# The query blocks of the scores: from one GpSimd product to four ScalarE copies, in a delta-rule and expert kernel on eight cores

## The chip, the cores and the metric

The kernel runs on the 8 cores of one Trainium2 chip. Each core has five engines with a queue of instructions each: TensorE (PE; its weight loads are shown as PEld), VectorE (DVE), ScalarE (ACT), GpSimd (POOL) and SyncE (SP), which here issues the transfers. An engine works through its queue in order, and the engines wait for each other by semaphores. The metric is the device time of the slowest core in microseconds (us), lower is better. The eight cores exchange nothing: each works on two of the sixteen sequences.

## The reference

The input is 16 sequences of 512 tokens with 128 features, in float32. A layer norm, an attention block of 16 heads with 8 features each, a residual, a second layer norm, a block of experts and a second residual follow each other. The attention is a delta rule that goes through a sequence in chunks:

```
for each chunk:                       # K, Q, V, B of one head; B = eta * K
    T     = tril(B @ K.T, -1)
    U     = inv(I + T) @ (V - B @ W)
    W_new = W + K.T @ U               # state
    W_avg = coef1*W_avg + coef2*W + K.T @ (U * w_i)
    O     = Q @ W_avg * a + Q @ W * c + T_mat * (Q @ K.T) @ U
x = x + rmsnorm(O) @ Wout + bout
x = x + sum over the 2 best of 8 experts of w * down(silu(gate(x)) * up(x)) + shared expert
```

`Q @ K.T`, taken for each head alone, are the scores that the change is about.

## The kernel before

A core cuts its two sequences into four quarters of 256 tokens (128 of each sequence). A quarter has two halves, j = 0 and 1, and each half is worked on as four blocks of 32 tokens. Features lie on the 128 partitions, so a block of `K` or `Q` is 128 rows by 32 tokens, and the rows of a head are 8 neighbours.

The work of a quarter has the following items. `prep` projects the normalised input to K, Q, V and eta on PE, ACT copies the results out, DVE adds the taps of a short convolution (`conv`) and scales K and Q to length one (`units`). `cross` on POOL (L1368) makes the products for the matrices T, PE sums them (`gram`, L597), ACT copies them to the tile `G`, and `solve` on DVE (L1145 and L1147, 15 pairs of instructions) solves the triangular systems. `u` and `w` are the recurrence: PE makes new values in the bank `ps_a` (L621, L627), ACT copies them to the tile `Uh` (L910), PE updates the state (L636), DVE copies it out as `Wm` (L1165). `S` (L610) makes the scores, `O` (L671) the outputs; `osum`, `onorm`, `oT`, `xout` finish the attention. `ln2` and `xn2` normalise its result: DVE makes the tile `x2n` (L1056), PE turns it, ACT copies it as `x2T_high` (L947). Then the 16 units of the experts run as `ffn`: PE makes gate and up (L554 to L556, three matmuls each), ACT takes the silu of the gate (L966), DVE multiplies it with up into `hid` (L1268), PE makes the down products and ACT weighs them into `wsum` (L961). While quarters 0 to 2 run, three banks take turns for the expert units.

The scores of a half are four matmuls of 128 by 128. Each pairs `KX`, one block of K with the heads laid out in four groups and zeros elsewhere, with `QX`, one block of Q in four copies, each masked to one head in four. `KX` is made by ACT in `blocks` (L891, four copies of 32 partitions), `QX` by POOL in its own `blocks` (L1376, one product of Q and the mask `headmask` over 128 by 512). `S` on PE waits for both, by the semaphores `blocks_sb` and `q_blocks`. `KX` and `QX` have two buffers each, one for each half.

The order of the work is written out by hand: `PLACES` gives each item of each quarter a place on a line of about 660, and each engine's queue holds its own part of the items in that order. `blocks` stands at the places 126, 127, 262, 268, 296, 381, 470 and 558 (two for each quarter); so the engines' queues hold KX and QX of one half at the same place of the line, whatever time the engines come there. Which place comes ahead of another says nothing of when the engine has time: ACT came to the first two at 54.1 us, POOL at 34.4 us. The quarters overlap: while the blocks of quarter 1 are made, the attention of quarter 0 ends, its `x2n` is made and its experts begin, and the preparation of quarter 2 runs. PE has extra matmuls without a use (`warm`, L768) at places where it would wait, for its clock.

Of the kernel before, what the change touches and what calls it, by code (L numbers as in the profile page):

```python
# [70 lines left out]
def done(n):  # L71

    return n + (1 + PRIMED)
# [198 lines left out]
def delta_rule_moe_block(nc, x, consts, split, weights, out):  # L272
    with ExitStack() as ctx:
# [528 lines left out]
        def _(act):  # L802
# [81 lines left out]
            def blocks(n, u, j):  # L884


                act.wait_ge(units, done(n.at(2, 1)))
                act.wait_ge(s_ps, done(n.at(NJ, j - 2)))
                for h in range(4):
                    r = slice(32 * h, 32 * h + 32)  # L890
                    ins = act.copy(KX[r, j % 2, :, h, :], K[r, u, j, :].rearrange("p (q t) -> p q t", q=NQ))  # L891
                ins.then_inc(blocks_sb, 1)

            def keys(n, v):

                act.wait_ge(z_ps, done(n.at(PACK * NJ, -PACK * NJ - 1)))
                act.wait_ge(w_ps, done(n.at(LINKS * NJ, -LINKS * NJ - 1)))
                for q in range(NQ):
                    r = slice(CT * q, CT * (q + 1))
                    ins = act.copy(KTb[r, v, :, q, :], ps_prep[r, 0:FREE].rearrange("p (j d) -> p j d", j=NJ))  # L900
                return ins
# [66 lines left out]
            def body(m, sm, item):  # L968
                kind, j, u = item[0], item[1], sm % 2
                if kind == "split":  # L970
                    split(j)
                elif kind == "ln1":
                    root(m, var_ready, rstd[:, sm], std_ready)
                elif kind == "ln2":
                    root(m, var2_ready, rstd2[:, :], std2_ready)
                elif kind == "prep":
                    prep(m, u, j)
                elif kind == "conv":
                    square(m, u, j)
                elif kind == "silu":  # L980
                    silu_v(m, u)
                elif kind == "inverse":
                    widen(m)
                elif kind == "blocks":
                    blocks(m, u, j)
                elif kind == "u":
                    new_values(m, j, item[2])
                elif kind == "O":
                    outputs(m, j)
                elif kind == "osquare":  # L990
                    square_o(m)
                elif kind == "osum":
                    root_o(m)
                elif kind == "oT":
                    turn_o(m)
                elif kind == "ffn":
                    ffn(m, j)
# [322 lines left out]
        @block.gpsimd  # L1320
        def _(pool):
            prime(pool, "pool")

            pool.memset(KX[:, :, :, :, :], 0.0)
            pool.memset(Uh[:, :, :], 0.0)
            pool.memset(KTb[:, :, :, :, :], 0.0).then_inc(wiped, 1)
            pool.wait_ge(weight_in, 32)
            pool.wait_ge(const_in, 16)
            prep_chain = Chain(pool, p_prep, 2)
            ffn_chain = Chain(pool, p_ffn, 4 * NJ)  # L1330

            def bias(n, s):

                pool.wait_ge(x_in[min(s, 1)], 16)
                pool.tensor_tensor(xb[:, s], xin[:, s], over(bout, 1, NJ), ALU.add).then_inc(xb_ready, 1)

            def mix(n, u):

                pool.wait_ge(prep_act, emptied(n, 4))
                pool.wait_ge(units, done(n.at(2, 0)))  # L1340

                pool.wait_ge(u_ps, done(n.at(LINKS * NJ, -LINKS * NJ - 1)))
                prep_chain.start(n)
                plain(pool)
                prep_chain.link(pool.tensor_scalar(beta[:, u], beta[:, u], -0.5, -0.5, ALU.mult, ALU.add))  # L1345
                prep_chain.step(pool.tensor_tensor(by_chunk(X[:, u, 1]), by_chunk(K[:, u]), of_chunks(beta[:, u]), ALU.mult))

            def mix_values(n, u):

                pool.wait_ge(v_silu, done(n.at(1)))  # L1350
                pool.wait_ge(u_ps, done(n.at(LINKS * NJ, -LINKS * NJ - 1)))
                prep_chain.start(n, 1)
                prep_chain.wait()
                pool.tensor_tensor(by_chunk(X[:, u, 0]), of_chunks(cv[:, u, 2]), of_chunks(beta[:, u]), ALU.mult).then_inc(v_mixed, 1)

            def of_chunks(ap):
                return ap.rearrange("p b (c t) -> p c b t", t=CT)

            def cross(n, u, s):

                if s == 0:
                    pool.wait_ge(solved, done(n.at(1, -2)))
                    prep_chain.start(n, 2)
                    prep_chain.wait()
                Kc = K[:, u].rearrange("p j (c t) -> p (j c) t", t=SUB)
                Bc = X[:, u, 1].rearrange("p j (c t) -> p (j c) t", t=SUB)
                m = SRC - s
                pool.tensor_tensor(G[:, u, OFF[s]:OFF[s] + NCH * m].rearrange("p (c t) -> p c t", c=NCH),  # L1368
                                   Bc[:, :, s + 1:], over(Kc[:, :, s], 2, m), ALU.mult).then_inc(gram_done, 1)

            def blocks(n, u, j):


                pool.wait_ge(units, done(n.at(2, 1)))
                pool.wait_ge(s_ps, done(n.at(NJ, j - 2)))
                pool.tensor_tensor(QX[:, j % 2], over(Q[:, u, j, :].rearrange("p (q t) -> p q t", q=NQ), 2, 4),  # L1376
                                   over(headmask.rearrange("p (h t) -> p h t", h=4), 1, NQ), ALU.mult).then_inc(q_blocks, 1)

            def stage(n, u, rs, j):


                pool.wait_ge(o_ps, done(n.at(NJ, j - 2)))
                s = j % 2
                if rs == 0 and j == 0:
                    pool.wait_ge(coef_in, 16)
                pool.wait_ge(units, done(n.at(2, 1)))
                c = PACK * (NJ * rs + j)
                in_chunks = lambda ap: ap.rearrange("p (h b) t -> p h b t", h=PACK)
                pool.tensor_tensor(in_chunks(QZ[:, s]), in_chunks(Q[:, u, j, :].rearrange("p (q t) -> p q t", q=NQ)),
                                   over(neg_inv_tri[:, c:c + PACK, :], 2, GB), ALU.mult).then_inc(q_staged, 1)  # L1390

            def usum(n, s, j):


                pool.wait_ge(u_sb, done(n.at(LINKS * NJ, LINKS * j + LINKS - 1)))
                if s - 1 in BY_DMA:
                    pool.wait_ge(u_out[j % 2], landed(n, j - 2))
                elif s:
                    pool.wait_ge(ux_repeated, spread_before(s - 1, j) + 1)
                if s == 0 and j == 0:  # L1400
                    pool.wait_ge(coef_in, 16)
                pool.wait_ge(z_ps, done(n.at(PACK * NJ, PACK * j - 1)))
                pool.tensor_tensor(UF[:, j % 2, :], Uh[:, 0, :], Uh[:, 1, :], ALU.add).then_inc(u_summed, 1)  # L1403
                pool.wait_ge(u_summed, done(n.at(2 * NJ, 2 * j)))
                pool.tensor_tensor(UZ[:, :], UF[:, j % 2, :], tri_before[:, NJ * s + j:NJ * s + j + 1].to_broadcast([P, P]), ALU.mult).then_inc(u_summed, 1)

            def body(m, sm, item):
                kind, j, u = item[0], item[1], sm % 2
                if kind == "bias":
                    bias(m, sm)  # L1410
                elif kind == "split" and j:

                    pool.wait_ge(w_high_in, 1 + j)
                    cols = SPLIT_COLS[j]
                    pool.tensor_tensor(w_low[:, cols], whole[:, cols], w_high[:, cols], ALU.subtract).then_inc(experts_split, 1)
                elif kind == "mix":
                    mix(m, u)
                elif kind == "values":
                    mix_values(m, u)
                elif kind == "cross":  # L1420
                    cross(m, u, j)
                elif kind == "blocks":
                    blocks(m, u, j)
                elif kind == "stage":
                    stage(m, u, sm, j)
                elif kind == "usum":
                    usum(m, sm, j)
                elif kind == "ffn" and FFN[j][0] == "down" and FFN[j][1] % 3 == 2 and m.c < STEPS - 1:
                    combine(pool, ffn_chain, m, u, FFN[j][1] // 3)

            steps(body)


# [70 lines left out]
```

## Time and profile before

| what | value |
|---|---|
| median of 3 runs (lowest to highest) | 246.57 us (245.85 to 251.37) |
| profiled execution | 246.5 us |
| its span on the slowest core, core 2 | 244.7 us |
| spans of the eight cores | 241.8 to 244.7 us |
| granted TensorE clock, mean of each core | 0.986 to 0.993 |
| PE busy | 206.2 us (84%) |
| DVE busy | 165.6 us (68%) |
| ACT busy | 141.2 us (58%), 362 instructions |
| POOL busy | 89.6 us (37%), 150 instructions |
| the eight products for QX on POOL | 1.26 to 1.29 us each |

The span goes from the first instruction to the last on that core; the time of the execution is 1.8 us more. The busy shares are means over the whole span. Between 100 and 200 us PE is close to 90% busy or more, and in the first hundred the engines wait for each other more often; so what a microsecond on ACT is worth differs from place to place, and has to be read from what is queued around it.

### The profile page before, as it was taken

How to read it: one execution, taken by the hardware profiler on the slowest of the kernel's cores; microseconds unless marked ns; L12 is line 12 of the kernel's file. 1: busy time of each engine (PE TensorE's matmuls, PEld its weight loads, DVE VectorE, ACT ScalarE, POOL GpSimd, SP SyncE). 2: the span in 40 equal slices, each digit the busy share in tenths (PEclk: the TensorE clock that was granted, in tenths of full speed). 3: DMA queues.
4: the chain of work that ended last, by engine and by line, in shares of the span. 5: the costliest groups of instructions: out<-in, count | busy, mean ns of one | idle time of the engine just before them, and what ended most of it. 6: DMA issues, size and time to landing. Idle time of an engine off the chain costs nothing.

```text
span 244.7 us, 6605 instructions; the slowest of 8 cores (241.8 to 244.7 us)
## 1 busy us (share of the span) xinstructions
PE 206.2 (84%) x2468; PEld 162.0 (66%) x2468; DVE 165.6 (68%) x461; ACT 141.2 (58%) x362; POOL 89.6 (37%) x150
## 2 busy tenths in 40 slices
PE   0298766798778896999999998999899999979891
PEld 0266524575345552788987686789678899859891
DVE  4346749897699967698998677899546471316533
ACT  2277244565456855985696573558676437375342
POOL 5133690008600397771000899610039401450000
PEclk9999998899999999999999999999999999999997
DMA  5994000000000000110200011020000000000000
GB/s 102 294 321 192 0 3 0 0 0 4 0 4 0 3 3 0 25 36 3 54 3 0 3 36 25 27 51 0 3 4 3 25 0 4 0 24 0 1 3 21
DMA packets 6720, 7.81 MB, mean 32 GB/s; under 512 B 2592, under 2 KB 5792, under 8 KB 6432
## 3 DMA queue, kind: packets, MB, share of 16 engines
q1 hardware_dynamic: 6688, 7.38, 11.0%
q8 instruction: 20, 0.33, 0.6%
q14 instruction: 12, 0.10, 0.1%
HBM read 6.07 MB, written 1.31 MB: 30 GB/s over the span
## 4 chain that ended last, share of the span: by engine, by line
PE 52%; DVE 18%; ACT 10%; issue 8%; DMA 5%; POOL 5%; SPq 2%; ACTq 0%; DVEq 0%; POOLq 0%
PE ps_f L554 6%; DVE tmp L1145 5%; PE ps_f L768 4%; DVE X L1147 4%; PE ps_f L555 4%; PE ps_f L556 4%; PE ps_f L758 4%; PE ps_f L754 3%; POOL G L1368 3%; PE ps_prep L597 3%; PE ps_a L627 3%; DMA c_all<-in_consts 3%; PE ps_b L610 2%; DVE cv L1094 2%; PE ps_w L636 2%
## 5 line engine op out<-in xcount | busy, mean ns | idle before, releaser
L554 PE MATMUL ps_f<-x2T_high,w_low 128*128 128x256 f32 (+1 forms) x106 | 34.8, 328 | 1.4 <-issue 1.4
L1145 DVE TENSOR_TENSOR tmp<-G,X 128x480 f32<-128x480 f32 (+14 forms) x60 | 29.4, 490 | 5.9 <-POOL G L1368 3.8
L555 PE MATMUL ps_f<-x2T_low,w_high 128*128 128x256 f32 (+1 forms) x106 | 29.8, 281 | 0.0
L556 PE MATMUL ps_f<-x2T_high,w_high 128*128 128x256 f32 (+1 forms) x106 | 29.7, 280 | 0.0
L1268 DVE TENSOR_TENSOR hid<-silu,ps_f 128x256 f32<-128x256 f32 x51 | 21.1, 418 | 11.5 <-ACT silu L966 8.9
L966 ACT ACTIVATE silu<-ps_f 128x256 f32<-128x256 f32 x51 | 19.4, 383 | 16.4 <-PE ps_f L556 15.6
L768 PE MATMUL ps_f<-c_all 128*128 128x256 f32 x104 | 28.5, 413 | 0.0
L1147 DVE TENSOR_TENSOR X<-X,tmp 128x480 f32<-128x480 f32 (+14 forms) x60 | 26.0, 433 | 1.4
L1368 POOL TENSOR_TENSOR G<-X,K 128x240 f32<-128x240 f32 (+14 forms) x60 | 24.8, 449 | 0.6
L1403 POOL TENSOR_TENSOR UF<-Uh 128x128 f32<-128x128 f32 x8 | 4.5, 561 | 52.3 <-ACT Uh L910 52.3
L554 PEld LDWEIGHTS ps_f<-x2T_high,w_low 128*128 128x128 f32 (+1 forms) x106 | 19.5, 184 | 5.7 <-issue 4.0
L768 PEld LDWEIGHTS ps_f<-c_all 128*128 128x128 f32 x104 | 20.6, 209 | 4.0 <-issue 1.4
L961 ACT ACTIVATE wsum<-ps_f,mixw 128x128 f32<-128x128 f32 x63 | 18.2, 369 | 8.5 <-PE ps_f L758 7.8
L1094 DVE SCALAR_TENSOR_TENSOR cv<-pre,w_all,cv 128x256 f32<-128x256 f32 x36 | 17.7, 493 | 4.0 <-ACT pre L841 3.1
L555 PEld LDWEIGHTS ps_f<-x2T_low,w_high 128*128 128x128 f32 (+1 forms) x106 | 19.7, 185 | 0.6 <-issue 0.6
L597 PE MATMUL ps_prep<-G,c_all 128*128 128x480 f32 x32 | 16.6, 600 | 3.9 <-ACT G L857 3.4
L556 PEld LDWEIGHTS ps_f<-x2T_high,w_high 128*128 128x128 f32 (+1 forms) x106 | 19.7, 185 | 0.1
L1345 POOL TENSOR_SCALAR beta<-beta 128x256 f32<-128x256 f32 x4 | 1.8, 453 | 43.8 <-DVE K L1125 43.7
L1165 DVE TENSOR_TENSOR Wm<-ps_w,c_all 128x256 f32<-128x256 f32 x31 | 13.0, 420 | 6.3 <-PE ps_w L636 6.3
L910 ACT ACTIVATE Uh<-ps_a,c_all 64x128 f32<-64x128 f32 x32 | 11.5, 360 | 10.0 <-PE ps_a L627 9.1
L758 PE MATMUL ps_f<-w_all,hid 64*128 64x128 f32 x112 | 16.2, 284 | 0.0
L754 PE MATMUL ps_f<-w_all,hid 128*128 128x128 f32 x112 | 15.7, 282 | 0.0
(194 smaller groups left out, 472.7 us busy)
## 6 DMA issues: line engine op xcount, KB each, us to landing
whole<-in_split SPq DMA_DIRECT2D x1, 1925.0 KB, 12.6
w_all<-in_weights SPq DMA_DIRECT2D x1, 1216.0 KB, 16.2
UX<-u_rows SPq DMA_DIRECT2D x16, 64.0 KB, 2.3
c_all<-in_consts SPq DMA_DIRECT2D x1, 516.0 KB, 13.6
u_rows<-KTb SPq DMA_DIRECT2D x2, 256.0 KB, 15.5
out_y<-x SPq DMA_DIRECT2D x4, 128.0 KB, 1.9
xin<-in_x SPq DMA_DIRECT2D x1, 384.0 KB, 14.5
c_all<-in_consts SPq DMA_DIRECT2D x1, 339.0 KB, 6.9
```

What stands on the lines that cost most here:

```text
L554: pe.matmul(o, lhs[1], rhs[0], start=True, stop=False)
L555: pe.matmul(o, lhs[0], rhs[1], start=False, stop=False)
L556: return pe.matmul(o, lhs[0], rhs[0], start=False, stop=True)
L597: mm = pe.matmul(ps_prep[:, 0:GCOLS], blockones, G[:, v, r * GCOLS:(r + 1) * GCOLS], start=True, stop=True)
L754: pe.matmul(bank[:, e * D:(e + 1) * D], hid[:, PAIRS * part + e, cols], wdown[:, PAIRS * part + e, :], start=e == 0, stop=False, skip_grou ...
L758: mm = pe.matmul(bank[:, e * D:(e + 1) * D], hid[r, E + e, cols], wdown[r, E + PAIRS * part + e, :], start=False, stop=e == PAIRS - 1, ski ...
L768: pe.matmul(ps_f[0][:, 0:2 * P], ident, c_all[:, 0:2 * P], start=True, stop=True)
L1094: ins = dve.scalar_tensor_tensor(out=cv[:, u, x_], in0=pre[:, u, x_, :, j:j + TOK], scalar=convw[:, x_, j:j + 1], in1=cv[:, u, x_], op0=AL ...
L1145: solve_chain.step(dve.tensor_tensor(tmp[:, :, :, 0:m], over(Ts, 1, 2), over(Xu[:, :, :, s], 3, m), ALU.mult))
L1147: ins = dve.tensor_tensor(Xu[:, :, :, s + 1:], Xu[:, :, :, s + 1:], tmp[:, :, :, 0:m], ALU.add)
L1268: dve.tensor_tensor(hid[:, k, :], silu[:, k % 2, :], bank[:, 0:FREE], ALU.mult).then_inc(ffn_dve, 1)
L1368: pool.tensor_tensor(G[:, u, OFF[s]:OFF[s] + NCH * m].rearrange("p (c t) -> p c t", c=NCH), Bc[:, :, s + 1:], over(Kc[:, :, s], 2, m), ALU ...
```

## The change

The eight products on POOL go. After its four copies for KX, ACT makes the query block of the same half by four more instructions: each takes the block of Q (128 partitions by 128 columns), scales it by one column of the mask (one value for each partition) and writes one of the four places in QX. The semaphore `q_blocks` is counted up by ACT then. No place in the order is moved.

```diff
+            def query_blocks(n, u, j):
+
+                act.wait_ge(units, done(n.at(2, 1)))
+                act.wait_ge(s_ps, done(n.at(NJ, j - 2)))
+                for h in range(4):
+                    ins = act.activation(QX[:, j % 2, :, h, :], Q[:, u, j, :].rearrange("p (q t) -> p q t", q=NQ), ACT.Copy,
+                                         scale=headmask[:, CT * h:CT * h + 1])
+                ins.then_inc(q_blocks, 1)
...
                 elif kind == "blocks":
                     blocks(m, u, j)
+                    query_blocks(m, u, j)
...
-            def blocks(n, u, j):
-
-
-                pool.wait_ge(units, done(n.at(2, 1)))
-                pool.wait_ge(s_ps, done(n.at(NJ, j - 2)))
-                pool.tensor_tensor(QX[:, j % 2], over(Q[:, u, j, :].rearrange("p (q t) -> p q t", q=NQ), 2, 4),
-                                   over(headmask.rearrange("p (h t) -> p h t", h=4), 1, NQ), ALU.mult).then_inc(q_blocks, 1)
...
-                elif kind == "blocks":
-                    blocks(m, u, j)
```

Lines of ACT behind the new function stand 9 higher in the changed kernel, lines of DVE 10 higher. On ACT, in quarter 0, both halves stand together, right ahead of the first copy of the recurrence, `Uh`. Before:

```order
L880 ACTIVATE sq<-norm,c_all 128x2x64 x4
L891 COPY KX<-K 32x4x32 x8
L910 ACTIVATE Uh<-ps_a,c_all 64x128 x2
L874 ACT_TABLE_LOAD
L874 ACTIVATE cv<-cv 128x256
```

With the change:

```order
L880 ACTIVATE sq<-norm,c_all 128x2x64 x4
L891 COPY KX<-K 32x4x32 x4
L899 ACTIVATE QX<-Q,c_all 128x4x32 x4
L891 COPY KX<-K 32x4x32 x4
L899 ACTIVATE QX<-Q,c_all 128x4x32 x4
L919 ACTIVATE Uh<-ps_a,c_all 64x128 x2
L874 ACT_TABLE_LOAD
L874 ACTIVATE cv<-cv 128x256
```

Eight new instructions stand ahead of `Uh`. The two halves of quarter 1 stand on ACT between `oT` and `x2T_high` of quarter 0; with the change:

```order
L941 COPY oT<-ps_b 128x256
L891 COPY KX<-K 32x4x32 x4
L899 ACTIVATE QX<-Q,c_all 128x4x32 x4
L919 ACTIVATE Uh<-ps_a,c_all 64x128
L857 COPY G<-ps_prep 128x480
L863 ACTIVATE rstd<-rstd,eps 128x2
L891 COPY KX<-K 32x4x32 x4
L899 ACTIVATE QX<-Q,c_all 128x4x32 x4
L857 COPY G<-ps_prep 128x480
L956 CAST x2T_high<-ps_f 128x256
```

The two rows of QX are new there, and the others are those of before. On POOL, at the end of quarter 0's `cross`, the piece of before is

```order
L1368 TENSOR_TENSOR G<-X,K 128x32
L1368 TENSOR_TENSOR G<-X,K 128x16
L1389 TENSOR_TENSOR QZ<-Q,c_all 128x128
L1376 TENSOR_TENSOR QX<-Q,c_all 128x512 x2
L1389 TENSOR_TENSOR QZ<-Q,c_all 128x128
L1345 TENSOR_SCALAR beta<-beta 128x256
```

and with the change the row of QX (two products) is gone and the two of QZ (`stage`, another product with Q) follow each other.

## Rows read from the trace of the kernel before

**Rows 1.** Chain that ended last, shares of the span by engine.
```profile
PE 52%; DVE 18%; ACT 10%; issue 8%; DMA 5%; POOL 5%; SPq 2%; ACTq 0%; DVEq 0%; POOLq 0%
```

**Rows 2.** Instructions of two lines: count, ns minimum/median/maximum, first and last start, form.
```profile
L1376 POOL TENSOR_TENSOR QX<-Q,c_all x8: 1255/1272/1285, 34.4 to 189.8; 128x512 f32<-128x512 f32 x8
...
L880 ACT ACTIVATE sq<-norm,c_all x16: 386/387/402, 23.4 to 132.9; 128x128 f32<-128x128 f32 x16
```

**Rows 3.** Timeline, 33.9 to 41.2: start us, length us, what, [idle before <- who ended it].
```profile
33.98 0.41 POOL L1389 TENSOR_TENSOR QZ<-Q,c_all 128x128 f32<-128x128 f32 x1
34.06 3.66 DVE L1145 TENSOR_TENSOR tmp<-G,X 128x480 f32<-128x480 f32 x1 [3.82 <-POOL G L1368]
34.35 2.48 POOL L1376 TENSOR_TENSOR QX<-Q,c_all 128x512 f32<-128x512 f32 x2
...
36.79 0.41 POOL L1389 TENSOR_TENSOR QZ<-Q,c_all 128x128 f32<-128x128 f32 x1
...
37.75 0.66 DVE L1147 TENSOR_TENSOR X<-X,tmp 128x480 f32<-128x480 f32 x1
...
39.67 0.38 ACT L828 ACTIVATE xT_high<-ps_prep 128x256 fp32r<-128x256 f32 x1 [0.53 <-PE ps_prep L576]
...
40.90 0.41 DVE L1086 TENSOR_TENSOR xT_low<-ps_prep,xT_high 128x256 fp32r<-128x256 f32 x1
```

**Rows 4.** Timeline of ACT around quarter 0's blocks.
```profile
52.89 1.28 ACT L880 ACTIVATE sq<-norm,c_all 128x128 f32<-128x128 f32 x4 [2.07 <-DVE norm L1113]
54.07 2.45 ACT L891 COPY KX<-K 32x128 f32<-32x128 f32 x8
...
56.86 0.36 ACT L910 ACTIVATE Uh<-ps_a,c_all 64x128 f32<-64x128 f32 x1 [0.34 <-PE ps_a L621]
```

**Rows 5.** Timeline around quarter 1's blocks, 90 to 97.4.
```profile
90.18 1.21 ACT L891 COPY KX<-K 32x128 f32<-32x128 f32 x4
...
91.55 0.36 ACT L910 ACTIVATE Uh<-ps_a,c_all 64x128 f32<-64x128 f32 x1 [0.16 <-PE ps_a L627]
...
92.54 0.56 ACT L857 COPY G<-ps_prep 128x480 f32<-128x480 f32 x1 [0.63 <-PE ps_prep L597]
...
93.33 1.20 ACT L891 COPY KX<-K 32x128 f32<-32x128 f32 x4
...
93.66 2.69 DVE L1056 TENSOR_SCALAR x2n<-x,mv,rstd 128x128 f32<-128x128 f32 x2
...
93.77 2.49 POOL L1376 TENSOR_TENSOR QX<-Q,c_all 128x512 f32<-128x512 f32 x2
...
96.94 0.37 ACT L947 CAST x2T_high<-ps_f 128x256 fp32r<-128x256 f32 x1 [1.83 <-PE ps_f L732]
```

**Rows 6.** Timeline of DVE: the two instructions of the next x2n, quarter 1's.
```profile
135.01 0.75 DVE L1056 TENSOR_SCALAR x2n<-x,mv,rstd 128x128 f32<-128x128 f32 x2
```

**Rows 7.** Stretches: length, busy us of PE, PEld, DVE, ACT, POOL, clock, DMA.
```profile
103.80:110.00 6.20, 6.20 (x133) 5.45 (x130) 5.91 (x14) 5.61 (x17) 4.55 (x6) 1.00 0.24 38
...
183.30:187.00 3.70, 3.70 (x76) 3.28 (x69) 3.25 (x9) 2.38 (x8) 3.47 (x6) 1.00 0.00 0
```

**Rows 8.** Timeline of ACT and DVE behind two of the later blocks.
```profile
125.65 0.32 ACT L927 ACTIVATE osum<-osum,eps 128x32 f32<-128x32 f32 x1
...
126.18 0.35 DVE L1200 RECIPROCAL osum<-osum 128x32 f32<-128x32 f32 x1
...
156.26 0.42 DVE L1268 TENSOR_TENSOR hid<-silu,ps_f 128x256 f32<-128x256 f32 x1 [0.36 <-ACT silu L966]
```

**Rows 9.** Timeline of ACT: its wait for PE behind quarter 3's first blocks.
```profile
157.21 0.38 ACT L966 ACTIVATE silu<-ps_f 128x256 f32<-128x256 f32 x1 [0.59 <-PE ps_f L556]
```

**Rows 10.** Stretches: length, PE busy us, granted clock, DMA.
```profile
37.40:40.80 3.40, 1.52 (x8) 1.00 0.00 0
40.80:44.20 3.40, 2.83 (x8) 0.50 0.00 0
...
57.80:61.20 3.40, 2.65 (x36) 1.00 0.04 7
```

## The prediction

> **What bounds the kernel now.** I read the chain of work that ended last first. It is more than half PE, but DVE, ACT and short issue times fill much of the rest [rows 1]: no engine alone sets the time, and the chain hands over every microsecond or two. So no busy share prices this change. I then went to the eight places where the blocks are made and asked at each what ACT does next and who waits for it, and at which place POOL's product is in anyone's way. For that I used the timelines around the places, and the busy time of each engine in those stretches.
>
> **The price of the new instructions.** The trace has no copy of Q into QX on ACT. The nearest row is ACT's widening copy (L880): the same engine and size, 128 partitions by 128, SBUF to SBUF, scaled by one column of a mask; it takes 0.387 us [rows 2]. They stand in fours as well: at 52.89 four of them start, and KX, the next in the queue, starts at 54.07, 1.18 us later, so they overlap [rows 4]. Four copies for KX, of fewer partitions, take 1.21 us [rows 5]. So four copies of Q cost about 1.2 us; without any overlap, if the scattered place in QX does not allow it, it would be 4 x 0.387 = 1.55 us. A lower end I take from the same row: four that wait for nothing cannot do better than 1.18 us here, and I know no row that is nearer. I take 1.2 us. Eight sets make 9.6 us of ACT time. POOL loses 8 x 1.27 = 10.2 us [rows 2]; of that only what somebody waited for counts.
>
> **The start of quarter 0's solve, what is gained.** The first instruction of the solve starts at 34.06 and takes 3.66 us; the one behind it, over the same 128 by 480 elements, takes 0.66 us [rows 3]. In its span POOL runs QZ, two products for QX and QZ again, back to back, to 37.20; the DVE instruction ends half a microsecond behind the last of them, so it was held for 3.0 us. With the two QX gone, 2.5 us come back. The Trainium skill, "SBUF — State Buffer", section "Who interferes with whom", says that a DVE instruction with two SBUF inputs is blocked by a GpSimd instruction that reads SBUF until that first one finishes. By that rule QZ at 33.98 alone would hold the solve, nothing would come back, and the sum below would be 0.8 us higher; the trace speaks against it, since the wait lasted through four instructions. I go by the row. How much of the 2.5 us passes on? After three pairs DVE comes to `xT_low`, at 40.90, which needs ACT's `xT_high`, finished at 39.67 + 0.38 = 40.05, and that chain does not touch POOL's product [rows 3]. So DVE can start `xT_low` at 40.1 and no sooner: **-0.8 us**. The rest of quarter 1's preparation hangs on `xT_low`, with ACT's part of it up to the blocks.
>
> **Quarter 0's blocks, what is paid.** ACT starts on the blocks at 54.07, 0.8 us sooner now: 53.27. KX takes 2.45 us for both halves, QX 2.4 us: 58.1. `Uh` stood right behind and started at 56.86, when PE's L621 was done [rows 4]. It starts at 58.1, so the whole recurrence, and PE's queue that waits for it, is **1.2 us later than before**. The 0.34 us that ACT stood idle there, and the gained 0.8, are already in that number.
>
> **Quarter 1's blocks.** First half: 1.2 us behind KX at 90.18. ACT has two small waits behind it, 0.16 ahead of `Uh` and 0.63 ahead of G [rows 5]; they take 0.8, and 0.4 are left: 1.6 us late. Second half: here the product on POOL is in the way as well. `x2n` takes 2.69 us for two instructions while POOL makes two QX [rows 5]; in the next quarter the same two take 0.75 us [rows 6]. So 1.9 us come back, and PE could have the turned tile at 96.94 + 1.6 - 1.9 = 96.6. But ACT, which copies it as `x2T_high`, had only 1.83 us idle there [rows 5], and comes 1.6 + 1.2 = 2.8 us later: 96.94 + 2.8 - 1.83 = 97.9. ACT ends the wait instead of DVE, and we stand **1.0 us late**: of 1.9 us gained 0.6 are seen.
>
> **The blocks of quarters 2 and 3.** POOL's products (four, one at a time) hold nobody I can see, so these four places only pay. At 103.8 to 110 PE is busy for all of 6.20 us, ACT for 5.61; from 183.3 to 187, around the last blocks, PE is busy throughout as well [rows 7]. The silu behind the blocks is what DVE's product waits for (it stood 0.36 us idle for it at 156.26), and the product frees PE's bank. The blocks at 122.69 stand ahead of the root for `osum`, which ends at 125.97; DVE's reciprocal follows 0.2 us behind it [rows 8]. So the cushion at each place is small, and of 1.2 us between nothing and all reaches PE. I take 0.85, near the upper end, since PE is full and DVE already waits: 4 x 0.85 = **3.4 us**.
>
> **The sum.** 1.0 + 3.4 = 4.4 us. The profiled execution took 246.5 us, 0.07 below the median of the runs: **250.9 us**, 1.8% more.
>
> **Costed at nothing.** POOL's shorter queue elsewhere: `cross`, UF and the sums of outputs come up to 1.3 us sooner, but the solves they feed stand on DVE behind products of the experts that wait for ACT's silu, which is later now. The waits in the new function are those KX already passed. PE's wait for `q_blocks`: S stands far behind the blocks in all quarters but the first, and there it stands behind `Uh`, which is later still. If it were not, a late QX would cost at most its own 1.2 us.
>
> **Rivals.**
>
> A, *the forecast*, 250 to 251.8 us: chance 0.45.
>
> B, *ACT's waits swallow the copies*. Two silus behind the blocks at 154.6, ACT stands idle for PE, 0.59 us [rows 9]. If this is true slack, and the other places have as much, 0.6 of each set are absorbed and 0.6 are left in place of 0.85; with half of that again taken by PE's own short waits, 0.4: 246.5 + 1.0 + 4 x 0.4 = 249.1 us. Against it: this wait is for PE, and PE itself depends on the silu made late. Chance 0.2.
>
> C, *PE's clock falls in quarter 0*. In the profile the clock fell to half (1.2 GHz) from 40.8 to 44.2, and between 37.4 and 40.8 PE had been busy for 1.52 us [rows 10]. In quarter 0 `Uh` waited for PE until 56.86 [rows 4]; with the change PE gets there at 56.0 and then waits for `Uh` from ACT at 58.1, 2 us of idle time that were not there. From 57.8 to 61.2 PE is busy for 2.65 us [rows 10]; if about half of that lies on the chain and runs at half speed, 1.3 us are added: 252.2 us. Chance 0.24. The Trainium skill, "TensorE: Matmul & The Clock Gate", "What's actually happening", makes the clock depend on how busy PE has just been; the fall at 40.8 agrees with that.
>
> D, *freeing DVE from POOL decides* (the other side, not slower). If `xT_high` comes sooner too, and ACT's copies fit into its waits, the two held instructions give back 2.5 and 1.9 us: 246.5 - 4.4 = 242.1 us. It decides if ACT gets to `Uh` and `x2T_high` before PE and DVE do. For it: the two longest stalls of DVE lie under POOL's product. Against it: ACT's idle time at `Uh` is 0.34 us for 2.4 us of new work. Chance 0.04.
>
> E, *the copies don't overlap*: 1.55 in place of 1.2 us. The two of quarter 0 and the last four add 6 x 0.35 = 2.1: 253.0 us. Chance 0.06.
>
> That the change does not do what it says: ACT would need another table for the scaled copy. It makes such copies under the tables of root and silu already, and the instruction order shows as many table loads as before. Chance 0.01.
>
> **From the chances to the numbers.** The likeliest case is A: 250.9 us. B below and C above are in the range, D and E are not: 248.6 to 253.0. A measurement of this kernel can tell about 2% from no change, which is 241.6 and 251.5 us here. Slower by more: a quarter of A (0.12), and C and E (0.30): 0.42. Faster by more: a part of D, 0.02. Between: 0.56. Within A alone I would give 250.0 to 251.8.
>
> **What the profile after would show.** Four ACT rows for QX behind each KX, near 0.39 us long, four in 1.2 us. The first solve instruction near 1.1 us long, `xT_low` 0.8 us sooner than before. `Uh` of quarter 0 right behind the last QX, without idle time, 1.2 us later. `x2n` in under 1 us, and `x2T_high` on ACT without a wait for PE ahead of it. The delay against before growing by 0.6 to 1.1 us at each of the last four blocks. If ACT still waits for PE at `x2T_high`, or the delay does not grow in quarters 2 and 3, the prediction is wrong there; a stretch of half clock near 58 would show C.

## The result: 257.6 us, and two different cores to read

The changed kernel takes **257.57 us** in the median (256.19 to 258.83, 4 runs), the kernel before 246.68 us beside it: a ratio of **1.040, 95% interval 1.035 to 1.045**. The forecast was 250.9 us with a range of 248.6 to 253.0: it said slower, but the time lies 4.6 us above the range. (An execution in which a core or a die ran longer at a lower clock than the rest is left out of a ratio where enough others are left; medians hold all.)

The first view of the profile after is that of the cores: span, and mean granted clock of TensorE.

```profile
core 0: 254.3 us, clock 0.950
core 1: 247.6 us, clock 0.986
core 2: 248.3 us, clock 0.992
...
core 7: 249.4 us, clock 0.985
```

The time is that of the slowest core, core 0, and it stands 5 us behind the next one. The other six stand at 247.3 to 248.7 us, where the spans of before were 241.8 to 244.7. In the other three executions it is the same picture with other cores: one to three of eight at 254 to 257 us with a mean clock of 0.94 to 0.97, the rest between 246.5 and 250.3. So there are two questions: what costs every core some 5 us, and what costs a few of them 6 to 7 us more.

The page of the profile shows where core 0 differs: its row of granted clock has four digits of 5 (slices of 6.4 us, from 57 us on), which the page of before does not have. The line shown with it is part 1, busy time by engine: ACT has 9 us more than before (QX alone is 10.2 us).

```profile
PE 213.5 (84%) x2468; PEld 164.5 (65%) x2468; DVE 160.6 (63%) x461; ACT 150.2 (59%) x394; POOL 79.3 (31%) x142
...
PEclk9999999995555999999999999999999999999998
```

The same in windows of core 0 (busy us and instructions of PE, PEld, DVE, ACT, POOL, then the granted clock): 1.00 up to 58.4, 0.50 until 82.3.

```profile
55.00:58.40 3.40, 1.51 (x25) 1.42 (x26) 0.85 (x2) 1.81 (x6) 3.40 (x8) 1.00 0.01 2
58.40:61.80 3.40, 2.80 (x31) 1.28 (x29) 1.63 (x4) 1.96 (x3) 2.27 (x8) 0.50 0.02 5
...
78.90:82.30 3.40, 3.40 (x28) 2.08 (x26) 2.23 (x6) 1.81 (x5) 0.00 (x0) 0.51 0.00 0
82.30:85.70 3.40, 2.93 (x51) 2.00 (x53) 3.26 (x9) 1.89 (x5) 0.00 (x0) 1.00 0.00 0
```

Now an undisturbed core. ACT's queue at quarter 0's blocks, on core 2 (start, length, idle time ahead in brackets), answers to [rows 4]: four scaled copies behind each KX, 0.39 us each, the next instruction 1.19 us behind their start, and `Uh` right behind the last, without idle time.

```profile
52.55 1.20 ACT L891 COPY KX<-K 32x128 f32<-32x128 f32 x4
53.77 1.28 ACT L899 ACTIVATE QX<-Q,c_all 128x128 f32<-128x128 f32 x4
54.96 1.20 ACT L891 COPY KX<-K 32x128 f32<-32x128 f32 x4
56.19 1.28 ACT L899 ACTIVATE QX<-Q,c_all 128x128 f32<-128x128 f32 x4
57.37 0.35 ACT L919 ACTIVATE Uh<-ps_a,c_all 64x128 f32<-64x128 f32 x1
```

And PE beside it, same core: the transpose for `Uh` is done at 55.3, and PE's next matmul needs `Uh`. It waits 2.47 us. Before, this wait was 0.45 us. All eight cores show 2.47 or 2.48.

```profile
55.02 0.27 PE L621 MATMUL ps_a<-c_all,X 128*128 128x128 f32 x1
57.77 0.33 PE L636 MATMUL ps_w<-Uh,KTb 128*32 128x32 f32 x16 [2.47 <-ACT Uh L919]
```

The two stalls of DVE beside POOL's products are gone. The first solve instruction takes 1.22 us in place of 3.66 [rows 3], and `xT_low` on core 3 starts 6.03 us behind it instead of 6.84, 0.81 sooner.

```profile
33.05 1.22 DVE L1155 TENSOR_TENSOR tmp<-G,X 128x480 f32<-128x480 f32 x1 [3.81 <-POOL G L1378]
...
39.08 0.42 DVE L1096 TENSOR_TENSOR xT_low<-ps_prep,xT_high 128x256 fp32r<-128x256 f32 x1 [1.55 <-ACT xT_high L828]
```

`x2n` takes 0.60 us for two in place of 2.69 [rows 5], and ACT comes to `x2T_high` straight from a copy of G: it waits for nobody there, as ACT itself is now the late one (core 2, DVE and ACT).

```profile
94.73 0.60 DVE L1066 TENSOR_SCALAR x2n<-x,mv,rstd 128x128 f32<-128x128 f32 x2
```
```profile
95.63 1.28 ACT L899 ACTIVATE QX<-Q,c_all 128x128 f32<-128x128 f32 x4
96.81 0.54 ACT L857 COPY G<-ps_prep 128x480 f32<-128x480 f32 x1
97.25 0.36 ACT L956 CAST x2T_high<-ps_f 128x256 fp32r<-128x256 f32 x1
```

To put the delays in numbers, I took on every core the start of some instructions, less the start of that core's first solve instruction, after minus before. On the cores 1 to 6 of the changed kernel, and on all eight cores of one of the experiments (e12_warm4_behind, below: the change with the clock kept up), the means are:

| start of | forecast | after, cores 1 to 6 | e12, eight cores |
|---|---|---|---|
| `xT_low`, quarter 1 | -0.8 | -0.81 on two, +0.06 on four | -0.84 |
| first `Uh`, quarter 0 | +1.2 | +1.18 | +1.13 |
| KX, quarter 1, second half | +1.6 | +1.73 | +1.67 |
| `x2T_high` behind it | +1.0 | +0.97 | +0.91 |
| `x2T_high` of the next quarter | +2.7 | +3.20 | +3.15 |
| end | +4.4 | +5.1 | +4.5 |

(The four cores with +0.06 show half clock from 25 to 29 us in that execution, ahead of `xT_low`.) The means at the first `Uh` are of unlike cores, and that they meet the forecast is in part luck. In the kernel before, seven of eight cores had half clock for 3.4 us from about 40 us on, as in [rows 10], ahead of `Uh`. Cores 3 and 5 of the changed kernel had none up to there, and their `Uh` is 0.28 us late; on the four with half clock at 25 it is 1.44 to 2.11. Like is compared with like on core 7, with half clock near 40 in both kernels: 1.15 us late; the five such cores of e12 are 0.87 to 1.32 late, 1.16 in the mean. There the term of 1.2 us holds.

So the sum is there as a mean, on nearly every line; the end is 0.7 us above it. What it lacks is core 0, where the first `Uh` is 0.27 us late and the first KX of quarter 1 (33 us further on in the kernel before) 7.82 us.

### The profile page after: what moved, and what is told of

The parts are those of the page before. It is cut to its first block, busy times and chain, and to the rows that moved or that the text cites. A ratio compares the mean times of both kernels' runs of the same rounds, so it can differ in the third digit from the quotient of the medians.

```text
span 254.3 us, 6629 instructions; the slowest of 8 cores (247.3 to 254.3 us)
## 1 busy us (share of the span) xinstructions
PE 213.5 (84%) x2468; PEld 164.5 (65%) x2468; DVE 160.6 (63%) x461; ACT 150.2 (59%) x394; POOL 79.3 (31%) x142
## 4 chain that ended last, share of the span: by engine, by line
PE 52%; DVE 17%; ACT 17%; issue 9%; DMA 3%; SPq 1%; ACTq 0%; POOL 0%; DVEq 0%
PE ps_prep L597 6%; PE ps_f L554 5%; DVE X L1157 4%; DVE tmp L1155 4%; PE ps_a L627 4%; PE ps_f L555 4%; PE ps_f L556 4%; PE ps_f L758 3%; ACT QX L899 3%; PE ps_f L754 3%; ACT KX L891 3%; DMA c_all<-in_consts 3%; PE ps_b L610 2%; PE ps_w L636 2%; DVE cv L1104 2%
## 5 line engine op out<-in xcount | busy, mean ns | idle before, releaser
L1155 DVE TENSOR_TENSOR tmp<-G,X 128x480 f32<-128x480 f32 (+14 forms) x60 | 27.4, 456 | 5.3 <-POOL G L1378 3.8
L768 PE MATMUL ps_f<-c_all 128*128 128x256 f32 x104 | 27.2, 397 | 0.0
L597 PE MATMUL ps_prep<-G,c_all 128*128 128x480 f32 x32 | 20.3, 721 | 5.1 <-ACT G L857 4.6
L768 PEld LDWEIGHTS ps_f<-c_all 128*128 128x128 f32 x104 | 19.5, 198 | 3.8 <-issue 1.6
L857 ACT COPY G<-ps_prep 128x480 f32<-128x480 f32 x16 | 8.9, 558 | 14.3 <-PE ps_prep L597 14.0
L636 PEld LDWEIGHTS ps_w<-Uh,KTb 128*32 128x32 f32 x496 | 7.4, 116 | 13.4 <-ACT Uh L919 6.9
```

Of the source, the lines that this page charges most:

```text
L597: mm = pe.matmul(ps_prep[:, 0:GCOLS], blockones, G[:, v, r * GCOLS:(r + 1) * GCOLS], start=True, stop=True)
L768: pe.matmul(ps_f[0][:, 0:2 * P], ident, c_all[:, 0:2 * P], start=True, stop=True)
L1155: solve_chain.step(dve.tensor_tensor(tmp[:, :, :, 0:m], over(Ts, 1, 2), over(Xu[:, :, :, s], 3, m), ALU.mult))
```

## Experiments: where the half clock comes from

**Theory 1**: the copies cost every core 4.5 to 5 us as summed up, and PE's new idle time ahead of `Uh` lets the granted clock fall on some cores, for some 24 us. **Rival**: such a core has trouble of its own, or gets it from ACT's load in the later quarters.

**e1_warm**: eight more keep-warm calls on PE, behind the four that stand there already.

```diff
-    ... 120, 134, 135, 136, 138, 195, ...
+    ... 120, 134, 135, 136, 138, 138.1, 138.2, 138.3, 138.4, 138.5, 138.6, 138.7, 138.8, 195, ...
```

> The changed kernel with eight more of the keep-warm matmuls (L768) on PE, just ahead of the transpose for quarter 0's first Uh, where PE stands idle for 2.5 us in the changed kernel. Theory 1 (two parts: ACT's copies cost every core 4.5 to 5.2 us, and PE's new idle time ahead of Uh lets the granted clock fall to half from about 58 to 82 us on some core, 6 us more): no half clock begins near 58 on any core, the slowest span falls from 254.3 to 248 to 250, the time to 251 to 252 us. Rival (a core falls to half clock for a reason that has nothing to do with that idle time): some core still has it, 256 to 258 us. Eight of them take 1.9 us by the rows of the same line, so they should end before Uh does and cost nothing.

Measured: 260.24 us (259.69 to 266.39). No core shows half clock near 58; and yet the kernel is slower. Two things came with it. I had counted rows, but a call is two matmuls: eight calls are 3.5 us and not 1.9, so `Uh` now waits 1.3 us for PE on every core. And three cores now fall to half clock at **170 us**. Just ahead of that, PE's output step of quarter 2 waits for the DMA of `UX`. Of the three cores that fall the longest wait is core 4's, 2.28 us (the others 1.87 and 2.05); of the five that don't fall they are 1.17 to 1.64 us, as on core 0. The rows are those of core 0 and of core 4.

```profile
168.18 0.46 PE L671 MATMUL ps_b<-UX,ST 128*32 128x32 f32 x32 [1.28 <-DMA UX<-u_rows]
```
```profile
170.03 0.66 PE L671 MATMUL ps_b<-UX,ST 128*32 128x32 f32 x32 [2.28 <-DMA UX<-u_rows]
```

The windows of core 4 show half clock from 169.7 on; it ends at 183.3.

```profile
166.20:169.70 3.50, 1.55 (x38) 1.14 (x38) 3.13 (x8) 0.39 (x1) 0.00 (x0) 0.99 0.29 58
169.70:173.10 3.40, 3.08 (x42) 2.79 (x43) 1.54 (x4) 2.29 (x4) 0.00 (x0) 0.50 0.00 0
```

So with the idle time near 58 filled no core falls there, and there is a second place of the same kind. `UX` is made from `UF`, which POOL makes from an `Uh` of ACT; `UF` goes out to `u_rows` in one transfer and comes back as `UX` in four. This `Uh` stands right behind the blocks at place 470. **Theory 2** adds this place. It is not the whole of it: the changed kernel has the same blocks there and no fall near 170 in its trace. In e1_warm the four transfers are slower as well. From the issue of the first to the landing of the last they take 4.3 to 5.4 us, most on the three cores that fall (5.0 to 5.4), where the changed kernel shows 3.3 to 4.3. Why they are slower is not shown.

**e2_pool_q0 and e3_act_q0**: the change split by quarters. `BY_ACT` names those in which ACT makes the query blocks, (1, 2, 3) in the first and (0,) in the second; POOL's old function makes the others, and each engine counts its own on a semaphore of its own. Later runs use the same. Against the changed kernel, on ACT:

```diff
+BY_ACT = (1, 2, 3)
...
                     blocks(m, u, j)
-                    query_blocks(m, u, j)
+                    if m.c in BY_ACT:
+                        query_blocks(m, u, j)
```

> GpSimd makes the query blocks in quarter 0 as before, ScalarE in quarters 1 to 3 alone. Theory 1: the first tmp of the solve takes 3.66 us again, Uh of quarter 0 is not late, no half clock near 58, and what is left is the price of the last six sets, of which the changed kernel's undisturbed cores show 3 to 3.5 us: 249.5 to 250.5 us. Rival (the six extra us come from ScalarE's load in the later quarters, or from a core's own trouble): 255 us or more.

Measured: 255.55 us, but from 250.04 to 257.18. The profiled execution is the one of 250.04, which is what theory 1 said, with all spans at 246.2 to 248.2, and no half clock near 58. In the other three a core or two stand at 252.8 to 255.4 us with a clock of 0.96 to 0.97. Their place isn't seen, as no trace was taken of them; a half clock as short as that at 170 in e1_warm gives such numbers. The kernel before has a core like that in some executions too (one of 13 beside this run). So theory 1 alone does not explain these three, and what does is not shown.

> ScalarE makes the query blocks in quarter 0 alone, GpSimd in quarters 1 to 3 as before. Theory 1: Uh of quarter 0 is 1.2 to 1.5 us late, and half clock from about 58 hits one or more cores: they are 7 to 8 us late, 253 to 254.5 us; the other cores 1 to 2 us late. Rival (half clock not from this place): all cores 1 to 2 us late, 248 us.

Measured: **252.79 us, ratio 1.026 (1.020 to 1.032)**, and in each of the four executions one or two cores are at 250 to 251 us with a clock of 0.94 to 0.97. Cores and clock row of the profiled one (the row is core 6's):

```profile
core 1: 249.9 us, clock 0.957
core 2: 242.8 us, clock 0.993
...
core 6: 251.3 us, clock 0.949
```
```profile
PEclk9999999996555999999999999999999999999998
```

Two of the eight sets are enough for the whole loss of a hit core: at the first KX of quarter 1, cores 1 and 6 are 8.0 and 8.4 us late, cores 2, 4, 5 and 7 between 0.2 and 0.5. The rival, 1 to 2 us on all cores, falls.

**e11_spare_q0**: the converse. The kernel before, with idle time added at that place and nothing taken from POOL.

```diff
                 ins.then_inc(blocks_sb, 1)
+                if n.c == 0:
+                    for h in range(4):
+                        act.activation(spare[:, j, :, h, :], Q[:, u, j, :].rearrange(...), ACT.Copy,
+                                       scale=headmask[:, CT * h:CT * h + 1])
```

> The kernel before the change, with dummy work: in quarter 0 ScalarE also makes the four scaled copies behind each KX, into a spare tile that nobody reads; GpSimd's product stays, and stays in use. Theory (the half clock near 58 comes from PE's idle time while ScalarE makes copies ahead of Uh): Uh comes 2.0 to 2.4 us late, as here nothing is gained at the start of the solve to make up for it, PE's idle time ahead of it grows from 0.45 to some 2 us, and one or more cores fall to half clock near 58 for some 20 us: 254 to 256 us, quiet cores 1 to 2 us late. Rival (it needs GpSimd's product gone): no half clock near 58, 248.5 us.

Measured: 253.63 us (248.93 to 254.81). PE's idle time ahead of the first `Uh` is 2.47 us again (2.00 on core 3), the first solve instruction takes 3.66 us as before the change, and core 6 falls to half clock from 59.2 to 83.1. The row of granted clock of that core, and its windows, the last from 83.1 on:

```profile
PEclk9999999997555899999999999999999999999999
```
```profile
62.60:83.10 20.50, 18.23 (x152) 9.24 (x148) 11.04 (x24) 7.06 (x17) 1.84 (x3) 0.50 0.00 1
83.10:86.50 3.40, 2.83 (x32) 1.81 (x31) 3.26 (x9) 2.07 (x6) 0.00 (x0) 1.00 0.00 0
```

So it is the idle time; POOL's product need not go for it. Two other cores (3 and 5) had half clock for 3.4 us there; and in one of the four executions, the one of 248.93, no core's mean clock is under 0.985. So the same idle time makes a core fall for long, for a short time or not at all.

Which of the three it is goes with where the core showed half clock earlier. In the traces of the changed kernel, e3 and e11 there are 24 cores. Of the 11 without half clock between 10 and 55 us four fall for 20 to 24 us, and none for 3.4. Of the six with half clock near 40 us four fall for 3.4 us, and none for longer. Of the seven with half clock near 25 us none falls. That is a pattern of three traces; what makes it stays open.

**e4_early_q0**: ACT in quarter 0 alone, but in its idle times.

```diff
-    blocks=(126, 127, 262, 268, 296, 381, 470, 558),
+    blocks=(52.5, 53.5, 262, 268, 296, 381, 470, 558),
+    qblocks=(63.5, 64.5, 262.5, 268.5, 296.5, 381.5, 470.5, 558.5),
```

> Like the one before, ScalarE in quarter 0 alone, but there both its sets (key and query blocks) are put ahead in its queue: the key blocks between the copies of G at 31.4 to 35.4 us, where ScalarE stood idle for 1.16 us each time, the query blocks behind xT_high (idle for 2.36 us) and behind the next pair of copies (2.12 us). Theory 1: the first tmp is short, ScalarE is free for Uh behind the widening copies, Uh starts near 54.5 in place of 56.86, PE has no new idle time, and 1.5 to 2.4 us are gained on the kernel before: 244.2 to 245 us. Rival (quarter 1's preparation, not quarter 0's recurrence, sets the pace there): 246 to 247 us.

Measured: 246.11 us, ratio **1.000 (0.997 to 1.003)**: against e3_act_q0, which does the same work at the old place, 6 to 7 us less, and no half clock near 58. But no gain on the kernel before. ACT is free for `Uh` and waits 2.69 us for PE (core 3):

```profile
54.09 0.36 ACT L927 ACTIVATE Uh<-ps_a,c_all 64x128 f32<-64x128 f32 x1 [2.69 <-PE ps_a L629]
```

PE comes late to the transpose because eight keep-warm matmuls, 1.89 us, stand ahead of it. `Uh` is only 0.5 to 1.7 us sooner than before (on one core 0.2 later), not the 2.4 I expected, and the end moves by -1.9 to +0.5.

**e5_early_all and e6_early_behind**: all quarters on ACT, quarter 0 early as in e4; then one set moved out of the way of the `Uh` that feeds `UX`. `BY_ACT` holds all four quarters; the difference of e6 from e5:

```diff
-    qblocks=(63.5, 64.5, 262.5, 268.5, 296.5, 381.5, 470.5, 558.5),
+    qblocks=(63.5, 64.5, 262.5, 268.5, 296.5, 381.5, 478.5, 558.5),
```

> ScalarE makes the query blocks in all quarters, but in quarter 0 both kinds of blocks stand early in its queue, in its idle times between 31 and 45 us. What is left of the change is the six sets of quarters 1 to 3. Theory 2 (half clock comes at two places: near 58, from PE's idle time ahead of Uh in quarter 0, and near 167, where PE's output step of quarter 2, L671, waits for UX, whose DMA chain starts with an Uh that the query blocks at place 470 make late): no half clock near 58 on any core; undisturbed cores at 245 to 247.5; L671 waits 0.2 to 1.3 us near 165, and in some executions a core falls to half clock there for 10 to 14 us: 249.5 us without that, 255 with it. Rival (the fall near 58 comes without ScalarE's blocks in front of Uh too): half clock from 58, 256 us.

> The kernel before this one, with one set moved: the query blocks for quarter 3's first half go behind the Uh of quarter 2 that stood behind them in ScalarE's queue (place 470 to behind 478). Theory 2: that Uh, UF and the DMA of UX are 1.2 us sooner, L671 near 165 waits no longer than in the kernel before the change (0 to 1.0 us), no half clock near 170 in any execution, 248 to 249.5 us in all of them. Rival (the fall near 170 has another source, as the six sets' load on ScalarE): it is there as often as without the move, 255 us in most executions.

Measured: e5_early_all 251.21 us, ratio 1.015 (1.006 to 1.024), with one execution of four at 256.13 in which a core has a clock of 0.962; e6_early_behind 250.54 us, ratio 1.012 (1.006 to 1.018), none of four above 251.02. Neither shows half clock near 58. ACT's rows around place 470 on core 0, of e5 and then of e6, show the move:

```profile
156.42 1.22 ACT L899 COPY KX<-K 32x128 f32<-32x128 f32 x4
157.67 1.28 ACT L907 ACTIVATE QX<-Q,c_all 128x128 f32<-128x128 f32 x4
159.24 0.36 ACT L927 ACTIVATE Uh<-ps_a,c_all 64x128 f32<-64x128 f32 x1
```
```profile
155.23 1.22 ACT L899 COPY KX<-K 32x128 f32<-32x128 f32 x4
156.88 0.36 ACT L927 ACTIVATE Uh<-ps_a,c_all 64x128 f32<-64x128 f32 x1
157.27 1.28 ACT L907 ACTIVATE QX<-Q,c_all 128x128 f32<-128x128 f32 x4
```

From KX to `Uh` it is 2.82 us in the one and 1.65 in the other. Near 165 PE waits for `UX` on all eight cores of e5 (0.22 to 1.32 us), on two of e6 (0.56 and 0.79), on the other six of e6 not at all. That is as theory 2 has it, and the ratio is at the upper end of what was expected (249.5 us of 246.5); that no execution of e6 shows a low core is weaker evidence, as e5 shows only one.

The waits have two parts, which the issue and landing of the transfers tell apart. On each core that waits, the wait is what the last of the four transfers took, less a slack that is the same on all cores: 2.1 us in the kernel before, 1.8 in the changed kernel and in e5, 2.8 in e6. So the changed kernel has 0.3 us less slack than the kernel before, and the move gives back 1.0. The other part is the transfer's own time: 2.0 to 3.1 us in e5; 3.6 and 3.4 on the two cores of e6 that wait, 2.4 at most on the other six.

**e12_warm4_behind**: the change as it is, with both places mended where they are: four keep-warm calls more ahead of the first `Uh`, and the query blocks of place 470 behind the `Uh`.

```diff
-    ... 138, 195, ...
+    ... 138, 138.1, 138.2, 138.3, 138.4, 195, ...
+    blocks=(126, 127, 262, 268, 296, 381, 470, 558),
+    qblocks=(126.5, 127.5, 262.5, 268.5, 296.5, 381.5, 478.5, 558.5),
```

> The changed kernel with both places mended where they are: four more keep-warm calls (two matmuls each, so 1.9 us by the rows of e1_warm) ahead of quarter 0's first Uh on PE, where it stands idle for 2.47 us on every core, and the query blocks of place 470 behind the Uh at 478. Theory 2: no half clock near 58 or 170 in any execution, all cores at 246.5 to 249.5, 250 to 251.5 us, which is the sum of the prediction without its rival C. Rival (the four are too few, or the falls have another source): 255 us or more.

Measured: **252.26 us (252.00 to 252.56), ratio 1.018 (1.013 to 1.023)**. That is 0.8 us above the upper end of what was expected, beside runs of the kernel before at 248.06 us, so the ratio is the better measure: the forecast of 250.9 over 246.57 is 1.0176. No core falls near 58 or 170, in the trace or by the clocks of the other executions (0.982 and more on every core). PE's wait for `Uh` on core 0:

```profile
53.37 3.62 PE L776 MATMUL ps_f<-c_all 128*128 128x256 f32 x16
56.83 0.27 PE L629 MATMUL ps_a<-c_all,X 128*128 128x128 f32 x1
57.84 0.33 PE L644 MATMUL ps_w<-Uh,KTb 128*32 128x32 f32 x16 [0.74 <-ACT Uh L927]
```

Near 166 PE waits for `UX` on no core. Near 153 core 2 waits 2.12 us for `UX`, longer than two of the cores that fell in e1_warm, and does not fall: a wait of that length does not bring half clock by itself. By the two ratios, 1.040 and 1.018, 5.5 of the 9.9 us that the change cost came from the clock and the wait for `UX`, and these two small edits together take them away; how much each does alone is not measured.

**e7, e8, e9, e10**: is there a faster kernel in what was learned? In e7 POOL keeps all its products and only waits in quarter 1 until `x2n` is done; e8 adds e4's early blocks; e9 adds KX of place 470 behind the `Uh`; e10 is that last move alone. The first piece is POOL's wait, the second the move as e10 has it.

```diff
                 pool.wait_ge(s_ps, done(n.at(NJ, j - 2)))
+                if n.c == 1:
+                    pool.wait_ge(x2n_ready, done(n.at(1, -1)))
```
```diff
-    blocks=(126, 127, 262, 268, 296, 381, 470, 558),
+    blocks=(126, 127, 262, 268, 296, 381, 478.5, 558),
```

> The kernel before the change, with one wait more on GpSimd: in quarter 1 its product for the query blocks starts behind x2n. x2n took 2.69 us for two instructions beside that product and 0.75 in the next quarter. If the product is what held it, x2n takes 0.75 us, and as ScalarE stood idle for 1.83 us ahead of x2T_high, 1.6 to 1.8 us pass on to x2T_high, and about as much to the end: 244.8 to 245.2 us. Rival (the recurrence, not x2n, sets the pace of quarter 1): x2n is short, but 246.5 us stay.

Measured: 246.24 us, ratio **0.994 (0.991 to 0.997)**, by the ratio what was expected (244.8 to 245.2 us of 246.5). The stall was real (core 0):

```profile
93.62 0.60 DVE L1056 TENSOR_SCALAR x2n<-x,mv,rstd 128x128 f32<-128x128 f32 x2
```
```profile
94.39 2.50 POOL L1378 TENSOR_TENSOR QX<-Q,c_all 128x512 f32<-128x512 f32 x2 [0.61 <-DVE x2n L1056]
```

`x2T_high` is 1.6 to 2.6 us sooner on seven cores and 0.9 on the eighth. At the end six are 1.2 to 3.5 us sooner, and two 1.3 later: those two waited 1.1 and 1.2 us for `UX` near 162, and lost the gain there.

> The run before this one, together with quarter 0's blocks early on ScalarE as in e4_early_q0 (which alone gave 246.1 us, a ratio of 0.9999). If the two do not meet: x2n 1.6 to 1.8 us, the early blocks 0.5 to 1: 244.2 to 245 us. If the gain is eaten at the output step of quarter 2, which waits for its DMA: 246 us.

Measured: 246.17 us, ratio 0.994 (0.990 to 0.998). `x2T_high` is 2.3 to 3.3 us sooner on all cores, the ends lie between -4.1 and 0.0. By the ratio that is the upper end of the first alternative, but it is no more than e7 gave without the early blocks, so the second has its part: what is won up to quarter 1 meets the waits for `UX` near 120, 147 and 162, of up to 1.3 us, on other cores each time.

> e8_early_x2n with one move more: quarter 3's first key blocks (place 470) go behind the Uh of quarter 2 that stood behind them in ScalarE's queue. Four copies of KX take 1.2 us there. Theory 2: this Uh, UF and UX's DMA are 0.5 to 1.2 us sooner, L671 near 160 waits less than in e8_early_x2n, where single cores waited up to 1.3 us, and the gain of 2 us at quarter 1 reaches the end on more cores: 244 to 245 us, no stretch of half clock near 165. Rival (the DMA's own time scatters by more than that, or the late blocks make quarter 3 wait): 246 us as e8_early_x2n.

Measured: **245.71 us (244.27 to 246.22), ratio 0.991 (0.987 to 0.994)**, 0.9% faster than the kernel before, by the ratio what theory 2 has. PE waits near 160 for 0.68 us on one core, 0.11 on another, and not on the other six; near 147 two cores still wait 1.22 and 1.46 us for `UX`. ACT's rows show `Uh` behind nothing but PE (core 0):

```profile
152.87 0.36 ACT L927 ACTIVATE Uh<-ps_a,c_all 64x128 f32<-64x128 f32 x1 [0.44 <-PE ps_a L635]
153.25 1.22 ACT L899 COPY KX<-K 32x128 f32<-32x128 f32 x4
```

> The kernel before the change with that one move alone: the key blocks of place 470 behind the Uh at 478. In the executions of the kernel before, single cores also show a mean clock of 0.96 to 0.97 and a span of 249 to 251 us in place of 243 to 245, which is what a half clock of 10 us near 165 makes. Theory 2 (the wait of L671 for UX starts it there too): such executions become rare, undisturbed ones stay at 246 to 246.5 us or gain up to 0.5. Rival (they come from elsewhere): as many of them as in the kernel before on the same chip.

Measured: 247.41 us, ratio 0.999 (0.997 to 1.001): no gain by itself, and in its trace three cores still wait 0.7 to 1.5 us near 164. The last transfer of `UX` took 3.6 to 3.9 us on these three, 2.0 to 3.0 on the others: here the transfer's own scatter makes the wait. Executions with one core at a clock of 0.96 to 0.98 and 248 us or more: one of 12, of the kernel before 6 of 19 on the same chip. That points to theory 2 for the kernel before too. But e7, without this move, has also one of 12 beside 10 of 24, so these counts do not isolate it, and no trace shows the kernel before in such an execution: open.

## Why the prediction was wrong

**The step that failed is the price of rival C**, with the chance that stood beside it. I had the place (near 58), the cause (PE reaches the transpose early and waits 2 us for ACT; measured 2.47), and the effect. I then priced it as the one fall that the trace of before showed, 3.4 us long [rows 10]: 1.3 us. For a fall of that length this is right. Core 7 of the changed kernel had one from 57.4 to 60.8 and was 1.5 us later at the next KX than at `Uh`; e3's core 3 and e11's core 5 the same, 1.5 and 1.4. But a fall at this place can also last 20 to 24 us: 7.5 us on core 0, 6.8 and 7.8 on e3's two cores, 7.6 on e11's core 6. The length of one fall elsewhere was no bound for the next. Why a fall here can last so long stays open.

The second part of the miss is the chance, 0.24. Eight cores are eight tries, and the time is the slowest core's. In the changed kernel, e3 and e11, with 2.0 to 2.5 us of idle time on each core of the traces, one to three cores had a mean clock of 0.97 or less in 11 of 12 executions. C should have been the likeliest case, at 250.9 + 6 or so. The range should have held it too.

By steps, the others:

- *Price of the copies*, 1.2 us for four: 1.19. Rival E (no overlap) is out.
- *Start of the solve*: 2.4 of the 2.5 us back, -0.8 passed on; held where PE's clock did not fall ahead of it. The wait did not end with the first QZ: with QX gone and both QZ left, the instruction takes 1.22 us.
- *Quarter 0's blocks*: +1.2; 1.15 and 1.16 where like is compared with like. The means of +1.18 and +1.13 are of cores from 0.28 to 2.18 us late.
- *Quarter 1's blocks*: 1.6, then 1.0; measured 1.73 and 0.97 in the mean (1.69 and 0.93 on the five like cores of e12), with ACT ending the wait, as forecast.
- *Quarters 2 and 3*: 4 x 0.85. On the cores 1 to 6 the four sets add 0.99, 1.03, 1.06 and 0.82 us in the mean (single cores from -0.2 to 1.9). The term was 0.5 us short, and its reason was incomplete: behind the third set these cores wait 0.73 us for `UX` in the mean, where they waited 0.30 before. The late `Uh`, through UF and the transfers, takes 0.3 us of slack; the rest is how long the last transfer took. I had costed POOL's side of this at nothing, looking only at what POOL does sooner.
- *Rival B* (waits swallow them): out, e12 gives 1.8% more, as much as the full sum, even with one set moved out of the way.
- *Rival D*: both stalls did come back (2.4 and 2.1 us); what decided was that ACT was not free, as the prediction said against it. e7, which takes back the stall of `x2n` without loading ACT, is 0.6% faster, so the mechanism is real; there POOL waits, which had the room.

The Trainium skill, "TensorE: Matmul & The Clock Gate", "What's actually happening", says that the throttled clock is the default and that activity is what releases it. The traces agree with the direction: eight calls more, or four, and the fall near 58 is gone. They also show that the full clock can stay away while PE works: on e11's core 6 PE was busy for 18.23 of 20.50 us, at half clock throughout.

The prediction weighed a rule of the Trainium skill, "SBUF — State Buffer", "Who interferes with whom", by which the first QZ alone would hold the solve and nothing come back. The run decided for the row: both QZ are still there, the two QX are not, and 2.4 us came back.

## What to carry to other kernels

Ask of every wait that a change adds on PE not only who is behind it, but also whether PE will stand idle there on all cores, as for 2.5 us here; with eight cores one of them is likely to pay the long price (11 of 12 executions here), and a fall seen elsewhere in the trace does not bound it. Look at the spans and clocks of all cores before reading the slowest one's delays: the undisturbed cores tell whether the sum was right, if cores with the same clock history are compared. Filler matmuls ahead of the wait are cheap (four calls, 1.7 us, did not make `Uh` later in e12), if their time is counted by call and does not outlast the wait.

## What was not expected of the hardware

- The same idle time of 2.47 us, in the same execution, brought half clock for 23.9 us on one core, for 3.4 us on another and none on six (the changed kernel).
- At half clock PE stayed busy (18.23 of 20.50 us, e11's core 6) and did not get the full clock back until 83.1 us.
- The wait for `UX` at one and the same output step scatters from core to core within one execution: in the kernel before it is 0.8 to 0.9 us on four cores near 162, and 0.1 or nothing on the other four. The last transfer of 64 KB took 2.8 to 3.0 us on the four, 2.0 to 2.2 on the others. What is gained upstream is lost again on the cores where it is long.
